# Cross-attention and a 4-bit gated FFN: raw transposes with rank-one centring in the front, tables in one load, loads on two queues

**Profiler page.** How to read it: one execution, slowest core, us unless ns; L and a number is a source line. 1 busy time by engine, 2 the same in 40 slices (tenths; PEclk the granted TensorE clock), 3 DMA queues, 4 the chain that set the end, 5 groups by cost and what they waited for, 6 DMA issues and landing times.

```text
span 56.7 us, 993 instructions; the slowest of 8 cores (55.7 to 56.7 us)
## 1 busy us (share of the span) xinstructions
PE 50.0 (88%) x235; PEld 28.8 (51%) x235; DVE 34.3 (60%) x70; ACT 23.6 (42%) x45; POOL 26.0 (46%) x53
## 2 busy tenths in 40 slices
PE   0899958959999997599999999999999999999900
PEld 0677847747446562242242423423638888766500
DVE  1007960788999978994549796989914700052330
ACT  1900335476006199097959999600307021000000
POOL 2891071197793186947995893998000000000000
PEclk9999999999999999999999999999999999999999
DMA  0399699999100000000000000000000000000022
GB/s 0 69 312 157 83 322 328 315 309 335 64 12 0 0 0 6 0 0 0 6 0 0 0 0 0 0 0 0 0 12 0 0 0 0 0 0 0 0 92 92
DMA packets 1589, 3.56 MB, mean 63 GB/s; under 512 B 304, under 2 KB 816, under 8 KB 1456
## 3 DMA queue, kind: packets, MB, share of 16 engines
q1 hardware_dynamic: 1440, 3.38, 21.4%
q10 hardware_dynamic: 144, 0.13, 0.6%
HBM read 3.24 MB, written 0.26 MB: 62 GB/s over the span
## 4 chain that ended last, share of the span: by engine, by line
PE 82%; DVE 7%; issue 3%; ACT 2%; DVEq 0%; ACTq 0%
PE psum L698 30%; PE psum L743 18%; PE psum L718 9%; PE psum L693 4%; PE psum L672 4%; PE psum L725 2%; DVE w_gu L427 2%; PE psum L788 2%; PE psum L805 2%; PE psum L810 2%; PE psum L668 2%; PE psum L712 2%; PE psum L777 2%; DVE probs L523 1%; PE psum L782 1%
## 5 line engine op out<-in xcount | busy, mean ns | idle before, releaser
L698 PE MATMUL psum<-w_gu,x2T 128*128 128x512 f32 (+1 forms) x40 | 19.2, 589 | 0.0
L743 PE MATMUL psum<-w_down,hiddenT 128*128 128x256 f32 (+1 forms) x44 | 10.5, 387 | 0.0
L344 POOL TENSOR_TENSOR w_gu<-late_words,w_gu 128x512 f32<-128x512 bf16 x8 | 9.1, 1163 | 2.4 <-ACT late_words L591 2.3
L427 DVE SCALAR_TENSOR_TENSOR w_gu<-words,psum 128x352 f32<-128x352 uint8 (+1 forms) x16 | 8.8, 598 | 2.1 <-PE psum L672 2.1
L698 PEld LDWEIGHTS psum<-w_gu,x2T 128*128 128x128 f32 x40 | 6.8, 189 | 6.0 <-issue 5.3
L743 PEld LDWEIGHTS psum<-w_down,hiddenT 128*128 128x128 f32 x44 | 8.0, 189 | 1.3
L718 PE MATMUL psum<-warm 128*128 128x256 bf16 x22 | 5.1, 415 | 1.6 <-DVE warm L494 1.6
L581 ACT ACTIVATE w_gu<-psum 128x512 f32<-128x512 f32 x8 | 4.3, 596 | 2.2 <-PE psum L672 2.2
L344 POOL TENSOR_TENSOR w_down<-late_words,w_down 128x512 f32<-128x512 bf16 x4 | 4.4, 1129 | 0.9 <-ACT late_words L591 0.9
L427 DVE SCALAR_TENSOR_TENSOR w_down<-down_words,psum 128x512 f32<-128x512 uint8 x7 | 4.4, 683 | 0.5 <-PE psum L668 0.5
L591 ACT ACTIVATE late_words<-words 128x512 bf16<-128x512 uint8 x8 | 4.6, 636 | 0.0
(11 more groups left out here) (107 smaller groups left out, 67.0 us busy)
## 6 DMA issues: line engine op xcount, KB each, us to landing
words<-words_in SPq DMA_DIRECT2D x2, 512.0 KB, 8.1
down_words<-down_in SPq DMA_DIRECT2D x1, 1024.0 KB, 10.9
words<-words_in SPq DMA_DIRECT2D x1, 352.0 KB, 6.4
ctx_order<-ctx_order_in SPq DMA_DIRECT2D x1, 256.0 KB, 3.3
x_order<-x_order_in SPq DMA_DIRECT2D x1, 256.0 KB, 3.4
out<-y SPq DMA_DIRECT2D x1, 128.0 KB, 1.7
out<-y ACTq DMA_DIRECT2D x1, 128.0 KB, 1.8
scale_parts<-scales_in SPq DMA_DIRECT2D x1, 124.0 KB, 4.7
```

What stands on the lines that cost most here:

```text
L344: pool.tensor_tensor(tile, late_words[:, n, :], tile, ALU.mult).then_inc(late_formed, 1)
L427: dve.scalar_tensor_tensor(out=tile, in0=source.bitcast(U8).rearrange("p (n t) -> p n t", t=4)[:, :, byte], scalar=-CENTRE, in1=scale, op0 ...
L698: pe.matmul(psum[:, acc_bank(c, gu), 0:WIDTH[c]], x2T[:, t, :], w_gu[c][:, gu, t, 0:WIDTH[c]], start=(t == 0), stop=False)
L743: mm = pe.matmul(down_ps[half], hiddenT[:, i, :], w_down[:, i, columns], start=(i == 0), stop=(i == DT - 1), skip_group_check=True)
```

**Starting point.**

| what | value |
|---|---|
| median of 3 timed runs | 58.24 us (58.1 to 58.26) |
| the profiled execution's own time | 58.25 us |
| its span on the slowest core | 56.7 us (cores 55.7 to 56.7 us) |
| TensorE matmul (PE) busy | 50.0 us, 88% |
| VectorE (DVE) busy | 34.3 us, 60% |
| GpSimd (POOL) busy | 26.0 us, 46% |
| ScalarE (ACT) busy | 23.6 us, 42% |
| chain that ended last | PE 82%, DVE 7%, issue 3%, ACT 2% |
| granted TensorE clock | full in all 40 slices |
| largest group | L698, the projections: 19.2 us in 40 instructions |

**Task.**

```python
def reference(x, ctx_4096, g_xattn, g_ffn, gate_*, up_*, down_*):     # x, ctx: (8, 128, 512) f32
    q = layernorm(x, eps=1e-5)
    sim = softmax(einsum('ncs,nds->ncd', ctx, q) * 128 ** -0.5, axis=1)   # over c, the rows of ctx
    x = x + tanh(g_xattn[0]) * einsum('ncd,ncs->nds', sim, ctx)
    h = layernorm(x, eps=1e-5)
    Wg, Wu, Wd = dequant(gate), dequant(up), dequant(down)               # 512x1376, 512x1376, 1376x512
    return x + tanh(g_ffn[0]) * ((silu(h @ Wg) * (h @ Wu)) @ Wd)
# dequant: W[k,n] = scales[g_idx[k],n] * (w4[k,n] - (z4[g_idx[k],n] + 1)), groups of 128 rows, eight 4-bit values in an int32
```

**Change tried.** Both x and ctx are now transposed as they were loaded. Only x's mean is taken out of the scores, by a rank-one product with the row of means of x and the row of negated sums of ctx; both rows come from two more transposes. The transposes land in four banks, and ScalarE and VectorE each copy a half of both. ScalarE makes both centred tiles; the centred ctx is scaled by 512 and `probs` by 1/512, and x2 is put together with a factor 512. Constants, integers and scales come in one load; x and that load are issued on ScalarE's queue, ctx and the words on SyncE's. The warm-up is 13 matmuls instead of 18 and 4. On VectorE the one-hots, the splits of scales, the down one-hots, x2, the second statistics, the unpacking of the words of chunks 1 and 2 and the copies and splits of the sums stand in another order; on GpSimd the zeros' work comes behind `probs`; on TensorE the zeros' part of chunk 0 is at j = 12.

```diff
-WARM_UP, WARM_BETWEEN = 18, 4
+WARM_UP = 13
...
-        consts, ints = sb("consts", [P, C_COLS], F32), sb("ints", [P, I_COLS], I32)
-        scale_parts = sb("scale_parts", [P, PARTS, S_COLS], F32)
+        tables = sb("tables", [P, C_COLS + I_COLS + PARTS * S_COLS], I32)
+        consts, ints = tables[:, 0:C_COLS].bitcast(F32), tables[:, C_COLS:C_COLS + I_COLS]
+        scale_parts = tables[:, C_COLS + I_COLS:C_COLS + I_COLS + PARTS * S_COLS].bitcast(F32).rearrange("p (c n) -> p c n", c=PARTS)
+        rows = sb("rows", [1, 2 * P], F32)
...
-        xT_ps, ctxT_ps, score_ps, x2_ps = psum[:, 0], psum[:, 1], psum[:, 2, 0:P], psum[:, 3]
+        score_ps, x2_ps = psum[:, 2, 0:P], psum[:, 3]
+        xT_ps, ctxT_ps = ([psum[:, bank, 0:2 * P] for bank in banks] for banks in ((0, 4), (1, 3)))
+        rows_ps = psum[0:1, 5, 0:2 * P]
...
             sp.dma_start(ctx_order[:, :], ctx_order_in).then_inc(ctx_order_loaded, 16)
-            sp.dma_start(x_order[:, :], x_order_in).then_inc(x_order_loaded, 16)
-            sp.dma_start(consts[:, :], consts_in).then_inc(consts_loaded, 16)
-            sp.dma_start(ints[:, :], ints_in).then_inc(ints_loaded, 16)
-            sp.dma_start(scale_parts[:, 0, :], scales_in).then_inc(scales_loaded, 16)
             for c in range(3):
                 sp.dma_start(words[c][:, :, :], words_in[c]).then_inc(words_loaded[c], 16)
             sp.dma_start(down_words[:, :, :], down_in).then_inc(down_loaded, 16)
...
-            pool.wait_ge(moments_made, 2)
-            pool.tensor_scalar(veps1, moments[:, 1, 1:2], EPS, None, ALU.add).then_inc(pool_ln1, 1)
+            pool.wait_ge(moments_made, 1)
+            pool.tensor_scalar(veps1, moments[:, 1, 1:2], EPS, float(P), ALU.add, ALU.mult).then_inc(pool_ln1, 1)
             pool.wait_ge(pool_ln1, 1)
             pool.wait_ge(half_pow_made, 1)
-            pool.tensor_tensor(rstd1, veps1, half_pow, ALU.pow).then_inc(pool_ln1, 1)
-            pool.wait_ge(pool_ln1, 2)
-            pool.tensor_scalar(score_scale, rstd1, float(P) ** -0.5, None, ALU.mult).then_inc(pool_ln1, 1)
+            pool.tensor_tensor(score_scale, veps1, half_pow, ALU.pow).then_inc(pool_ln1, 1)
...
-            pool.tensor_copy(to_turn[:, 2, :, :].rearrange("p b (j r) -> p (b j) r", j=GROUPS)[:, :, 0:PARTS * GD].rearrange("p u (c g) -> p u c g", c=PARTS),
-                             high_half3(scale_parts[:, :, GU_COLS:S_COLS]).rearrange("p c (u g) -> p u c g", g=GD)).then_inc(down_scales_placed, 1)
 
 
             pool.wait_ge(hot_made, 1)
             pool.tensor_copy(w_gu[0][:, 0, :, SHORT:SHORT + 2 * GI].rearrange("p t (m g) -> p t m g", m=2), hot_gu[:, :, :, 0:GI]).then_inc(hot_sum_made, 1)
 
 
+            pool.wait_ge(tanhs_made, 1)
+            pool.tensor_scalar(tanh_x, tanhs[:, 0:1], 1.0 / D, None, ALU.mult).then_inc(tanh_x_made, 1)
+
+            pool.wait_ge(probs_made, 1)
...
+            pool.wait_ge(parts_made, 4)
+            pool.tensor_copy(to_turn[:, 2, :, :].rearrange("p b (j r) -> p (b j) r", j=GROUPS)[:, :, 0:PARTS * GD].rearrange("p u (c g) -> p u c g", c=PARTS),
+                             high_half3(scale_parts[:, :, GU_COLS:S_COLS]).rearrange("p c (u g) -> p u c g", g=GD)).then_inc(down_scales_placed, 1)
...
-            def scale_part(n):
-
-                if n == 1:
-                    dve.wait_ge(scales_loaded, 16)
-                else:
-                    dve.wait_ge(parts_made, n - 1)
-                source = scale_parts[:, n - 1, :]
-                dve.tensor_tensor(scale_parts[:, n, :], source, high_half(source), ALU.subtract).then_inc(parts_made, 1)
+            def scale_part(n, first, last):
+
+                if first == 0 and n == 1:
+                    dve.wait_ge(tables_loaded, 16)
+                if n == 2:
+                    dve.wait_ge(parts_made, 1 if first == 0 else 3)
+                source = scale_parts[:, n - 1, first:last]
+                dve.tensor_tensor(scale_parts[:, n, first:last], source, high_half(source), ALU.subtract).then_inc(parts_made, 1)
...
             dve.wait_ge(ctx_order_loaded, 16)
-            ln_stats(0, ctx_order[:, :])
-            dve.wait_ge(moments_made, 1)
-            dve.tensor_scalar(ctx_c[:, :], ctx_order[:, :], moments[:, 0, 0:1], None, ALU.subtract).then_inc(ctx_centred, 1)
+            dve.tensor_reduce(ctx_sum, ctx_order[:, :], AX_X, ALU.add, negate=True).then_inc(stats_made, 1)
+            dve.wait_ge(ctx_turned, 2)
+            dve.tensor_copy(ctxT[:, 2:4, :], ctxT_ps[1].rearrange("p (t m) -> p t m", t=2)).then_inc(ctxT_copied, 1)
             dve.wait_ge(x_order_loaded, 16)
             dve.bn_stats(stats[:, 1, :], x_order[:, :]).then_inc(stats_made, 1)
-            group_step(0)
             dve.wait_ge(stats_made, 2)
             dve.bn_aggr(moments[:, 1, :], stats[:, 1, :]).then_inc(moments_made, 1)
+            dve.wait_ge(x_turned, 2)
+            dve.tensor_copy(xT[:, 2:4, :], xT_ps[1].rearrange("p (t m) -> p t m", t=2)).then_inc(xT_copied, 1)
+            dve.wait_ge(moments_made, 1)
+            dve.tensor_scalar(neg_mean, moments[:, 1, 0:1], -1.0, None, ALU.mult).then_inc(neg_mean_made, 1)
+            dve.wait_ge(rows_turned, 1)
+            dve.tensor_copy(rows[:, :], rows_ps).then_inc(rows_copied, 1)
+            group_step(0)
+
+            dve.wait_ge(scored, 1)
+            dve.tensor_reduce(neg_max, score_ps, AX_X, ALU.max, negate=True).then_inc(max_made, 1)
+            scale_part(1, 0, GU_COLS)
+            dve.wait_ge(max_made, 1)
+            dve.wait_ge(pool_ln1, 2)
+            dve.tensor_tensor(exp_bias, neg_max, score_scale, ALU.mult).then_inc(bias_made, 1)
             group_step(1)
-            dve.wait_ge(moments_made, 2)
-            dve.tensor_scalar(neg_mean, moments[:, 1, 0:1], -1.0, None, ALU.mult).then_inc(neg_mean_made, 1)
+            scale_part(2, 0, GU_COLS)
             group_step(2)
             one_hots()
-            scale_part(1)
-
-            dve.wait_ge(scored, 1)
-            dve.tensor_reduce(neg_max, score_ps, AX_X, ALU.max, negate=True).then_inc(max_made, 1)
-            dve.wait_ge(max_made, 1)
-            dve.wait_ge(pool_ln1, 3)
-            dve.tensor_tensor(exp_bias, neg_max, score_scale, ALU.mult).then_inc(bias_made, 1)
-            scale_part(2)
-            unpack_zeros()
             dve.wait_ge(exp_made, 1)
             dve.reciprocal(exp_inv, exp_sum).then_inc(inv_made, 1)
             dve.wait_ge(inv_made, 1)
-            dve.wait_ge(tanhs_made, 1)
-            dve.tensor_scalar(probs[:, :], probs[:, :], exp_inv, tanhs[:, 0:1], ALU.mult, ALU.mult).then_inc(probs_made, 1)
+            dve.wait_ge(tanh_x_made, 1)
+            dve.tensor_scalar(probs[:, :], probs[:, :], exp_inv, tanh_x, ALU.mult, ALU.mult).then_inc(probs_made, 1)
+            unpack_zeros()
             unpack(flat(words[0]), words_loaded[0])
-            down_one_hots()
+            for n in range(1, 3):
+                scale_part(n, GU_COLS, S_COLS)
             dve.wait_ge(x2T_made, 1)
             dve.tensor_copy(x2T[:, 2:4, :], x2T_ps[1].rearrange("p (t m) -> p t m", t=2)).then_inc(x2T_copied, 1)
             for n in range(4):
                 weight(n)
+            down_one_hots()
+            for n in range(4, 8):
+                weight(n)
 
             dve.wait_ge(valued, 1)
-            dve.tensor_tensor(x2[:, :].rearrange("p (r t h) -> p t h r", t=KT, h=2), x2_ps.rearrange("p (t h r) -> p t h r", t=KT, h=2),
-                              x_order[:, :].rearrange("p (t h r) -> p t h r", t=KT, h=2), ALU.add).then_inc(x2_made, 1)
-            for n in range(4, 8):
+            dve.scalar_tensor_tensor(out=x2[:, :].rearrange("p (r t h) -> p t h r", t=KT, h=2), in0=x2_ps.rearrange("p (t h r) -> p t h r", t=KT, h=2),
+                                     scalar=float(D), in1=x_order[:, :].rearrange("p (t h r) -> p t h r", t=KT, h=2),
+                                     op0=ALU.mult, op1=ALU.add).then_inc(x2_made, 1)
+            unpack(flat(words[1]), words_loaded[1])
+            for n in range(8, 10):
+                weight(n)
+            copy_sums()
+            sum_split(0)
+            for n in range(10, 12):
                 weight(n)
             dve.wait_ge(x2_made, 1)
             ln_stats(2, x2[:, :])
-            unpack(flat(words[1]), words_loaded[1])
+            sum_split(1)
+            weight(12)
+            sum_split(2)
+            weight(13)
             unpack(flat(words[2]), words_loaded[2])
-            copy_sums()
-            weight(8)
-            sum_split(0)
-            weight(9)
-            weight(10)
-            sum_split(1)
-            weight(11)
-            sum_split(2)
-            for n in range(12, 16):
+            for n in range(14, 16):
                 weight(n)
             unpack(flat(down_words[:, 2:4, :]), down_loaded)
...
+            act.dma_start(x_order[:, :], x_order_in).then_inc(x_order_loaded, 16)
```

(73 more changed lines are left out.)

**Forecast.** The prediction took the kernel before to be bound by TensorE from about 24 us. It summed 58.24 + 0 (front) + 3.8 (wait in the middle) + 0.5 (clock or short waits) = 62.5 us, range 60.8 to 64.2.

**After the run.** New time over old: 1.214, so slower.

| | before | changed |
|---|---|---|
| median | 58.17 us (57.76 to 58.26, 4 runs) | 70.59 us (70.06 to 70.92, 4 runs) |
| ratio | 1 | 1.214 (95% interval 1.204 to 1.225) |
| profiled execution | 58.25 us | 70.79 us |
| spans of the cores | 55.7 to 56.7 us | 64.2 to 69.3 us |
| PE, DVE, ACT, POOL busy (us) | 50.0, 34.3, 23.6, 26.0 | 55.0, 34.2, 24.1, 25.5 |

The change costs 12.4 us, almost three times the 4.3 us that were forecast.

What follows compares the result with a forecast made beforehand.

Steps and rivals of the forecast that it cites:

- The step on the hold: Middle, second chunk: gathers wait for ScalarE's copies behind the centring; TensorE stands still almost 5 us and resumes 3.8 us late.
- The term for the clock: Behind the middle's idle stretch: 0.5 us added, an estimate for a lower granted clock or short waits.
- The step on the front: Up to the probability products: scores end about 1 us earlier, later one-hots spend it again; start stays near 12.6, net 0.
- strongest other side: Whole kernel: gathers not held by the centring, front's 1 us kept, end near 56.8 us; chance of faster 0.05.

**Why the prediction was wrong.**

The direction was right; the time, 70.6 us, lies far outside the forecast of 62.5 us (60.8 to 64.2).

**The main cause.** The change moves the unpacking of the third chunk's words on VectorE behind six more weight tiles, while ScalarE's list still centres those words ahead of copying the gathered scales that TensorE's ring of four banks waits for. TensorE stands still and then works at the half clock. With only this unpacking put back early, the changed kernel took 64.1 us instead of 70.6; with only this move made in the kernel before, that took 66.1 us instead of 58.2. So of the 12.4 us this one instruction carries 6.5 (taken out) to 7.9 (put in alone). The rest was lost in the front, 5.5 us on the slowest core. That is most of what the forecast lacked: 5.5 us in the front, 2.3 in the clock behind the hold and 0.4 in the hold itself, on that core.

**The step on the hold** said that the copies stand behind the centring, TensorE stands still for almost 5 us between the second and third product of the second chunk and resumes 3.8 us late. The mechanism was right. The trace shows TensorE waiting 4.25 us for the copy. The third product starts at 35.96 us, not 26.25, 9.7 us late; 5.5 of these were there when the probability products began, so the middle adds 4.2, against 3.8 forecast. This term was nearly right.

**The term for the clock** was mis-sized: it was put at 0.5 us, an estimate for a lower clock or short waits behind the idle stretch. It measured 2.8 us in the middle alone on the slowest core (1.6 to 2.9 over the eight): behind the idle stretch the four projection instructions took 3.78 us instead of 1.98, and two more 1.94 instead of 1.13. The page of the profile shows the granted clock at half from just after the idle stretch until about 42 us. The page TensorE: Matmul & The Clock Gate of the Trainium skill, Part 1 (The HAM clock gate), says that the array's clock is at 1.2 GHz when it has been idle and at 2.4 GHz under work; the doubled durations agree. An idle stretch of TensorE thus has two prices, itself and what comes after it.

**The step on the front failed.** It said that the front would gain 1 us by the raw transposes and lose it again by the one-hots, net 0. The probability products instead began at 18.1 us, not 12.6: the whole 5.5 us. On the slowest core VectorE's first work on ctx began 2.9 us later than before (7.37 instead of 4.45), the score products only 1.4 later, as the way from ctx to the scores took 1.5 us less; the maximum, behind scores at the half clock, 3.1 later; and the probability products, behind the one-hots and more work at the half clock, 5.5 later. Three things were in it.

First, the loads. The prediction did not ask what two queues do to each other, and took ctx to land as before. With x and the tables on ScalarE's queue VectorE's first work on ctx began between 4.5 and 7.4 us, by core, against 3.8 to 4.9 before. With all three on one queue, in order, it was 3.9 to 5.0, and the time 2.4 us less (68.2). A late ctx went with slow scores as well: over the six profiled kernels with the raw transposes, the scores took 2.0 us or more instead of 1.13 on all 13 cores where the work on ctx began at 5.7 us or later, and on 4 of the 35 where it began by 5.1. Holding the words back until x had landed changed nothing (70.5 us), so it is not the words.

Second, the one-hots. The prediction had them 1.6 us behind the scores; the trace has TensorE idle for 1.87 us there. But it weighed this against the scores' earlier end at the full clock. On five cores the clock was at half already ahead of this wait and stayed there: the products of the centred x took 2.08 us instead of 1.16. On the three others the scores and those products began at the full clock behind it, and the probability products took 2.02 us instead of 1.13 on two; they began at 13.0 to 13.2 us there, not at the 11.6 to 12.6 of before, so without a late ctx too the front lost about 1 us. With the unpacking and the queue put back, making the one-hots ahead of the wait for the scores brought 62.1 us to 59.1, and the fastest run of each 60.7 to 57.7.

Third, the remainder. With those three orders put back seven of eight cores ran in 55.1 to 55.7 us, under the 55.7 to 56.7 of before; one had its scores at twice the duration and took 57.5, which alone makes the run 59.1 us. So the rest of the change looks like a gain where the clock stays full: on the seven cores the score products start at 7.0 to 7.5 us, against 7.7 to 8.8 before. How much of it the raw transposes, the rank-one centring and the halved copies carry each was not tried. The gain lies under three orders that cost much more.

**The account.** 70.6 less 6.5 (unpacking), less 2.0 (queue, on top of that: 64.1 to 62.1), less 3.0 (one-hots) leaves 59.1, 1.0 above before; in the profiled run of that kernel one core makes it, the one with its scores at half speed. With the fastest run of the last two kernels it goes 70.6, 64.1, 60.7 and 57.7 us, which ends 0.5 below before; those are one run each, and the other three of each lie 1.4 us or more above, so whether all three orders put back give a kernel faster than before is not settled. The prediction's strongest other side, 56.8 us, had the gathers not held by the centring; the timeline shows them held.

What stays open: which of x and the tables delays ctx, why the DMA rate falls for about 1 us near 5 us, as it did in kernels with one queue as well, and why the clock is at half on single cores whose loads were early, which a longer warm-up might mend. Two cores, one of each of the two kernels with the most put back, ran the same matmuls up to the scores within 0.01 us of each other, and the scores took 1.13 us on one and 2.04 on the other.

**What to carry to other kernels.**

When an instruction is moved down one engine's list, follow what stands behind it in every other engine's list: here a ring of four banks let TensorE be held by words for a tile that it did not need for another six products. Price an idle stretch of TensorE with the half clock behind it, and price it also where it is short: here 1.9 us of it, among small products with waits between them, were followed by half speed on cores that had run at full speed until then. Put the load that the first step waits for ahead of the others in one queue; with x and the tables on a second queue it came up to 2.4 us later here (7.4 instead of 5.0 on the last core).

**What was not expected of the hardware.**

- A stretch at the half clock cost about half as much as the hold that brought it: on the slowest core 2.8 us behind 5.3. In the kernel before with the one move, the projections still ran at the half clock 6 us after the idle stretch ended (3.78 us for four, from 35.70 to 39.48).
- The granted clock in the records can be wrong. One core of the changed kernel with the unpacking put back shows the full clock in every stretch and took 2.04 us for the score products, which take 1.13 on four others; with the one queue and the early one-hots as well, one core shows a mean clock of 1.000 with the same 2.04. The Trainium skill's page TensorE: Matmul & The Clock Gate warns that the records of the clock gate have been seen to be unreliable; these rows agree. Durations of like instructions are the better witness.
- The cores differ by up to 2.9 us in when VectorE can begin on the same first load (4.50 to 7.37 us) once two queues are in use, against 1.1 before (3.79 to 4.90), and a chip's time is that of its unluckiest core.
